# Two-layer attention and expert kernel: expert tiles unrolled, a ring of twelve token tiles, the second bias as bf16 rows, projections and last norm moved within the tiles

## Chip, cores and metric

One core of one Trainium2 chip runs the kernel. The metric is the device time of one execution in microseconds (us), the median of three runs.

## What is computed

Two layers act on 2 x 1024 tokens of 128 features, all float32. Each layer normalises x, then adds an attention branch and a feed-forward branch of the normalised x. The change touches the expert parts of both feed-forward branches and the end of the second layer's attention branch:

```
# layer 0, routed feed-forward (no bias)
one_hot = one_hot(argmax(xf @ gate_w + gate_b), E)
h = gelu(einsum('td,edh->teh', xf, w1), approximate=True)
y = einsum('teh,ehd->ted', h, w2)
out = einsum('te,ted->td', one_hot, y)
# layer 1, attention branch: its end
out = Z.reshape(b, s, 128) @ Wo.T + x
out = (out - mean) / sqrt(var + 1e-5) * gamma + beta
# layer 1, routed feed-forward, with biases b1 and b2
h = gelu(einsum('td,edf->etf', x, w1) + b1[:, None, :], approximate=False)
y = einsum('etf,efd->etd', h, w2) + b2[:, None, :]
out = y[expert of t, t] * score[t]
x = x + attention branch + feed-forward branch
```

## The kernel before

The five engines have an instruction stream each, and semaphores order them. Layer 0 runs its splat and multi-head attention first (to 464 us in the trace), then its expert tiles, tag `m0` (to 521 us). Layer 1 runs projections and a windowed attention (to 930 us), then its expert tiles, tag `m1` (to 1002 us), and the tail.

**Expert tiles.** Tokens are sorted by expert into 24 tiles of 128 (`MTILES`). Let n be a tile's number within its layer. For each tile SP loads the sorted tokens into a ring `xs` of `XR` = 6 tiles (`load_tile`, L523). PE works in steps (`expert_tiles`, L1366): step n issues `turned(n+1)` (transposition, L1375), `hidden(n)` (first product, L1381) and `results(n-1)` (second product, L1391). For `m1` a product of `ones[0:1]` with one row of `b2_row` adds the bias (L1395); its address comes from a register that PE loads from `tile_expert`.

The class `TileCopies` (L343) has the three copies of a tile. `transposed` moves the turned tokens out of PSUM. `weights` copies the 128x1024 (`m1`: 128x1028) weights of the tile's expert from `wall` into the ring `wcur`, at an address from `value_load`. `results` moves the second product to `ys`. DVE makes these copies in all of `m0`, and in `m1` from tile 10. Before tile 10 of `m1` ACT makes them, between its gelus (`gelus`, L968). POOL sends every result to DRAM with an indirect DMA (`send_results`, L615).

The first 4 tiles of `m0` and the first 10 of `m1` are written out (`LOOP_FROM`). The following 18 and 12 stand in engine loops of six tiles a turn (`tile_loop`, L137), and the last two are written out again.

**Projection and last norm.** `project` (L1565) puts the four `Wo` products of the windowed attention behind steps 6 to 9 of `m1` on PE. DVE adds the residual to each and takes statistics (`projected`, L2021, and `ln_stats`, L1593). Only after the last of them does DVE take over the tile copies. When all tiles are done, ACT takes a square root (`norm`, L804), DVE the reciprocal (`ln_scales`, L1610), both apply the norm to half the tokens each, and DVE multiplies by gamma and adds to `x_tok` (L2038, L2039):

```
        ln_scales(2)
        ln_apply(xn_tok, tmp_tok, 2, "attn1_done")
        chain(dve.tensor_tensor(xn_tok[:], xn_tok[:], row(rows["L1_attn_gamma"][:]), ALU.mult), st)
        chain(dve.tensor_tensor(x_tok[:], x_tok[:], xn_tok[:], ALU.add), st)
```

Then four chunks of gathered expert results are added, 16 operations in all (L2044), and each chunk is stored by SP.

Of the kernel before, what the change touches and what calls it, by code (L numbers as in the profile page):

```python
# [34 lines left out]
P = 128  # L35
# [44 lines left out]
XR = 2 * ER  # L80
# [3 lines left out]
LOOP_FROM = {"m0": 4, "m1": 10}  # L84
EW = HID + FT * D
# [78 lines left out]
def build(nc, ctx, a, out):  # L164
# [33 lines left out]
    warm = sb("first_root", [P, 1])  # L198
    lnb = sb("first_norm_columns", [P, B, 8, MT])
# [134 lines left out]
    b2_row = sb("b2_row", [1, E * D])  # L334

# [7 lines left out]
    class TileCopies:  # L343
# [46 lines left out]
    def _(sp):  # L390
# [128 lines left out]
        def expert_tiles(tag, dst):  # L519
# [3 lines left out]
            def load_tile(turn, u):  # L523
                if not (isinstance(turn, int) and turn * XR + u < XR):

                    sp.wait_ge(sem(f"tile_ys_stored{u % ER}"), (turn * 2 + (u - XR) // ER + 1) * 16)
# [5 lines left out]
            with sp.Fori(n0 // XR, (n0 + MTILES) // XR - 1) as turn:  # L532
# [12 lines left out]
        load(b2_row[:], a["L1_ffn_b2"].rearrange("(o e) d -> o (e d)", o=1), "w_l1")  # L545
# [34 lines left out]
    def _(pool):  # L580
# [3 lines left out]
        pool.memset(eps_sq[:], LN_EPS * LN_EPS)  # L584
        pool.memset(eps[:], LN_EPS).then_inc(sem("consts_ready"), 1)
# [29 lines left out]
        def send_results(tag):  # L615
# [55 lines left out]

        def store_max(X):
# [5 lines left out]
        for X in range(HALVES):  # L678
# [115 lines left out]
    def _(act):  # L794
# [97 lines left out]
        act.wait_ge(sem("wg_norm2"), 1)  # L892
# [52 lines left out]
        for c in range(NCH):  # L945
            cs = slice(c * CH, (c + 1) * CH)
            act.wait_ge(sem("d2_in_psum"), c + 1)
            act.activation(gaussT[:, cs], ps[0:S, c, :], ACT.Relu, bias=scol[:, 4:5]).then_inc(sem("d2_ready"), 1)
            act.wait_ge(sem("d2_ready"), c + 1)
            act.activation(gaussT[:, cs], gaussT[:, cs], ACT.Exp, scale=scol[:, 3:4]).then_inc(sem("gauss_exp"), 1)  # L950
            act.wait_ge(sem("gauss_exp"), c + 1)
# [16 lines left out]
        def gelus(tag, func, copies=None):  # L968
# [17 lines left out]
            tile_loop(act, step, tag)  # L986
# [104 lines left out]
        norm(2, xn_tok, tmp_tok)  # L1091
# [3 lines left out]
    def _(pe):  # L1095
# [38 lines left out]
        def v_products(c):  # L1134
# [6 lines left out]
            if c == 2:  # L1141
                pe.wait_ge(sem("gate1_w_ready"), 1)
# [199 lines left out]
        for b in range(B):  # L1342
# [18 lines left out]
        m.then_inc(sem("splat_in_psum"), 1)  # L1361
# [4 lines left out]
        def expert_tiles(tag, between=None):  # L1366
# [18 lines left out]
            def results(turn, u):  # L1385
# [26 lines left out]
            tile_loop(pe, step, tag)  # L1412
# [42 lines left out]
        pe.wait_ge(sem("w_l1"), 6 * 16)  # L1455
# [123 lines left out]

        expert_tiles("m1", between=project)  # L1580
# [3 lines left out]
    def _(dve):  # L1584
# [110 lines left out]
        dve.tensor_reduce(wgs[:, 0:1], wgn[:], AX, ALU.add).then_inc(sem("wg_norm2"), 1)  # L1695
# [3 lines left out]
        dve.tensor_scalar(wgn[:], wg[:], wgs[:, 3:4], None, ALU.mult).then_inc(sem("wgn_ready"), 1)  # L1699
        dve.wait_ge(sem("gate1_w_in_psum"), 1)  # L1700
        dve.tensor_copy(wgT[:], ps[0:16, 7, 0:E]).then_inc(sem("wgT_ready"), 1)
        dve.wait_ge(sem("gate1_w_in_psum"), 2)
        dve.tensor_copy(wv_gate[:, D:D + E], ps[:, 7, 0:E]).then_inc(sem("gate1_w_ready"), 1)
# [129 lines left out]
        for b in range(B):  # L1833
            dve.wait_ge(sem("xg_in_psum"), b + 1)
            dve.tensor_copy(xg[:, b, :], ps[:, b, 0:S]).then_inc(sem("xg_ready"), 1)
        for b in range(B):
            dve.wait_ge(sem("gv_in_psum"), b + 1)
            dve.tensor_copy(gvT[:, b, :], ps[:, 2 + b, 0:S]).then_inc(sem("gv_ready"), 1)
        for b in range(B):
            dve.wait_ge(sem("gvw_in_psum"), b + 1)  # L1840
            dve.tensor_copy(gvw[:, b, 0:D], ps[0:S, 4 + b, 0:D]).then_inc(sem("gvw_ready"), 1)
        dve.wait_ge(sem("splat_in_psum"), 1)
# [13 lines left out]
        def tile_copies(copies, n0, start, tag):  # L1856

            def step(turn, u, first=False, last=False):
# [11 lines left out]
            tile_loop(dve, step, tag)  # L1870
# [159 lines left out]

        n = FIRST_TILE["m1"] + LOOP_FROM["m1"]
# [53 lines left out]
```

## Time and profile before

| | us |
|---|---|
| median of 3 runs (lowest, highest) | 1016.2 (1015.6, 1017.97) |
| the profiled execution, its own time | 1019.31 |
| its span, first to last instruction | 1017.6 |
| mean granted TensorE clock | 0.938 |
| busy: PE, DVE, ACT, POOL | 909.2, 802.7, 612.2, 435.2 |

The profiled execution is 3.1 us above the median, and 1.7 us of its time lie outside the span. Rows of a timeline give the start, the busy time and what was done, and in square brackets how long the engine was idle before and what released it. A row "x8" merges eight instructions. A granted clock of 1.00 is 2.4 GHz, and 0.50 is 1.2 GHz.

### The profile page before, as it was taken

The page shows a single profiled execution, that of the slowest core. Times are in us where ns is not written, and L with a number is a line of the kernel's source. Part 1 is how long each engine was busy: PE and PEld are TensorE (multiplying, and loading weights), DVE is VectorE, ACT ScalarE, POOL GpSimd, SP SyncE. Part 2 cuts the span into 40 slices and gives each one's busy share as a digit, 9 for nine tenths or more (in the row PEclk, how much of TensorE's full clock was granted, in tenths as well). Part 3 has the DMA queues.
Part 4 walks back from the last instruction along what each step waited for, and adds up shares of the span by engine and source line. Part 5 has one row for each costly group of instructions (what it writes and reads, how often), then busy time and mean ns, then how long its engine had stood idle before and what let it go on. Part 6 is the DMA issues. An engine that isn't in the chain of part 4 may idle for free.

```text
span 1017.6 us, 21986 instructions
## 1 busy us (share of the span) xinstructions
PE 909.2 (89%) x8032; PEld 457.9 (45%) x8033; DVE 802.7 (79%) x1644; ACT 612.2 (60%) x936; POOL 435.2 (43%) x681
## 2 busy tenths in 40 slices
PE   4559999999999999988948999999999999997993
PEld 2212222222222221857945455555555555555883
DVE  6589999999999991634665898889999899985345
ACT  6207777777777779461226566566666666656743
POOL 3042120000100005052531499997877778784332
PEclk9659999999999999976988999999999999998987
DMA  4334712021130000511236111110000000000113
GB/s 119 106 104 75 153 45 71 3 70 37 36 76 10 2 1 2 166 37 37 65 107 186 32 36 36 36 30 23 27 23 28 22 28 23 27 20 12 45 45 102
DMA packets 70619, 53.55 MB, mean 53 GB/s; under 512 B 8533, under 2 KB 64837, under 8 KB 70518
## 3 DMA queue, kind: packets, MB, share of 16 engines
q1 hardware_dynamic: 67445, 46.73, 17.5%
q0 software_dynamic: 3072, 5.48, 1.7%
q8 instruction: 63, 1.03, 0.4%
q14 instruction: 39, 0.31, 0.1%
HBM read 38.21 MB, written 13.69 MB: 51 GB/s over the span
## 4 chain that ended last, share of the span: by engine, by line
PE 71%; DVE 11%; POOL 6%; ACT 5%; issue 4%; DMA 2%; SPq 1%; DVEq 0%; ACTq 0%; POOLq 0%
PE ps L1229 12%; PE ps L1213 11%; PE ps L1180 9%; PE ps L1548 8%; PE ps L1511 8%; PE ps L1381 4%; PE ps L1391 4%; PE ps L1524 3%; PE ps L1499 3%; DVE mx_halves L1721 3%; PE ps L1532 2%; POOL arena L762 1%; DVE z_and_den L2005 1%; POOL arena L744 1%; ACT arena L920 1%
## 5 line engine op out<-in xcount | busy, mean ns | idle before, releaser
L1721 DVE TENSOR_REDUCE mx_halves<-ps 128x1 f32<-128x512 f32 x512 | 329.8, 686 | 23.7 <-PE ps L1180 18.7
L920 ACT ACTIVATE arena<-ps 128x1024 f32<-128x1024 f32 x256 | 248.1, 1021 | 109.7 <-PE ps L1213 109.6
L1968 DVE TENSOR_REDUCE key_max<-ps 128x64 f32<-128x1024 f32 x128 | 156.6, 1224 | 27.6 <-PE ps L1511 20.3
L1229 PE MATMUL ps<-arena 128*32 128x512 f32 x1024 | 137.0, 607 | 0.6 <-ACT arena L920 0.6
L1053 ACT ACTIVATE arena<-ps 128x1024 f32<-128x1024 f32 x128 | 131.1, 1024 | 10.6 <-PE ps L1532 8.6
L1213 PE MATMUL ps<-arena 123*128 123x512 bf16 x512 | 135.6, 386 | 0.3
L1511 PE MATMUL ps<-arena 64*128 64x256 f32 x1024 | 132.9, 379 | 1.0 <-POOL arena L744 1.0
L1180 PE MATMUL ps<-arena 48*128 48x512 bf16 x512 | 105.0, 407 | 25.8 <-DVE mx_halves L1721 21.0
L1062 ACT ACTIVATE xnT_and_red<-ps 128x256 f32<-128x256 f32 x128 | 49.2, 384 | 130.1 <-DVE xnT_and_red L1997 127.5
L667 POOL CAST max_parts<-neg_max 128x16 bf16<-128x16 f32 x16 | 3.1, 193 | 260.6 <-DVE neg_max L1710 247.0
L1180 PEld LDWEIGHTS ps<-arena 48*128 48x128 bf16 x512 | 24.7, 93 | 181.7 <-DVE mx_halves L1721 168.0
L1511 PEld LDWEIGHTS ps<-arena 64*128 64x128 f32 x1024 | 98.4, 188 | 10.3 <-ACT arena L1045 2.0
L619 POOL DMA_INDIRECT m_results<-arena x48 | 52.0, 1082 | 82.7 <-DVE arena L1876 62.8
L762 POOL TENSOR_TENSOR arena<-xnT_and_red 128x512 f32<-128x512 f32 x64 | 81.2, 1268 | 6.2 <-ACT xnT_and_red L1062 6.2
L1548 PE MATMUL ps<-arena 128*32 128x256 f32 x1024 | 80.8, 386 | 2.6 <-ACT xnT_and_red L1062 2.1
L1548 PE MATMUL ps<-arena,quad_rows 128*32 128x256 f32 x1024 | 81.0, 381 | 0.0
L744 POOL TENSOR_TENSOR arena<-arena 128x512 f32<-128x512 f32 x64 | 69.2, 1082 | 17.2 <-DVE arena L1926 17.2
L1213 PEld LDWEIGHTS ps<-arena 123*128 123x128 bf16 x512 | 39.0, 98 | 70.0 <-ACT arena L920 33.7
L752 POOL TENSOR_TENSOR arena<-arena,quad_rows 128x256 f32<-128x256 f32 x64 | 46.8, 732 | 51.5 <-PE ps L1548 47.6
L1045 ACT ACTIVATE arena<-arena,head_columns 128x256 f32<-128x256 f32 x128 | 63.0, 499 | 0.1
L1381 PE MATMUL ps<-arena 128*128 128x128 f32 x384 | 56.1, 293 | 4.0 <-DVE arena L1876 2.6
L1532 PE MATMUL ps<-spread_max,block_max_parts 64*128 64x512 bf16 x256 | 49.3, 380 | 11.4 <-DVE block_max_parts L1984 11.4
(297 smaller groups left out, 1298.3 us busy)
## 6 DMA issues: line engine op xcount, KB each, us to landing
arena<-v_padded SPq DMA_DIRECT2D x128, 64.0 KB
arena<-in_L_ffn_w SPq DMA_DIRECT2D x2, 2048.0 KB, 9.6
arena<-in_L_ffn_w SPq DMA_DIRECT2D x16, 256.0 KB, 6.0
m_tokens_sorted<-xnT_and_red SPq DMA_DIRECT2D x2, 1548.0 KB, 16.1
arena<-m_tokens_sorted SPq DMA_DIRECT2D x48, 64.5 KB, 1.8
arena<-q_parts SPq DMA_DIRECT2D x32, 96.0 KB
arena<-q_parts SPq DMA_DIRECT2D x80, 32.0 KB
arena<-k_parts SPq DMA_DIRECT2D x24, 96.0 KB
```

The costliest lines, as they stand in the source:

```text
L744: pool.tensor_tensor(qk[:, p % PRING], q.unsqueeze(3).broadcast_to([P, B, TB, W]), kw, ALU.mult) \
L762: chain(pool.tensor_tensor(sum8, of[:, :, 0:8], of[:, :, 8:16], ALU.add), st)
L920: act.activation(probs[:, k % 2, 2 * pair:2 * pair + 2, :], ps[:, 2 * pair:2 * pair + 2, :], ACT.Exp, scale=SCALE) \
L1053: act.activation(wprobs[:, n % 2].rearrange("p g s j -> p (g s j)"), ps[:, 2 * (n % SRING):2 * (n % SRING) + 2, :].rearrange("p a n -> p ( ...
L1180: pe.matmul(ps[:, MX + (r + half) % MXN, :], Qs[side, slot, (qh * HG + h) * CH + q * P:(qh * HG + h) * CH + (q + 1) * P], keys[side, slot, ...
L1213: mm = pe.matmul(ps[:, SC + h, :], Ks[0:SK, slot, h * T + m * P:h * T + (m + 1) * P], Qs[0:SK, slot, (qh * HG + h) * CH:(qh * HG + h + 1) ...
L1229: mm = pe.matmul(ps[32 * h:32 * h + 32, YB, :], Vg[:, G % RING, m, h, :], probs[:, n % 2, h, :], start=m == 0, stop=m == MT - 1)
L1381: m = pe.matmul(ps[:, 1 + u % ER, f * P:(f + 1) * P], wcur[:, u % ER, f * P:(f + 1) * P], xsT[:, u % ER, :], start=True, stop=True)
L1511: mm = pe.matmul(ps[:, 2 * (n % SRING) + x, g2 * TB * W:(g2 + 1) * TB * W], kdiag[side, c % 2, i, g2 * HG * WIN:(g2 + 1) * HG * WIN], qk[s ...
L1548: mm = pe.matmul(ps[32 * g:32 * g + 32, SUMS, part * TB * W:(part + 1) * TB * W], lhs, wprobs[:, n % 2, g].rearrange("p s j -> p (s j)"), ...
L1721: dve.tensor_reduce(mxh[:, X % 2, i % 2, i // 2:i // 2 + 1], ps[:, MX + r % MXN, :], AX, ALU.max, negate=True).then_inc(sem("ring_taken"), 1)
L1968: dve.tensor_reduce(cmax[:, n % 2].rearrange("p (g s) -> p g s", s=TB), ps[:, t:t + 2, :].rearrange("p a (g s j) -> p (a g) s j", s=TB, j= ...
```

## The change

- `tile_loop` writes its steps out in both layers. SP's loop of tile loads is written out too.
- The ring of token tiles has twelve places. `hid` moves behind `ys`, and its space now reaches into that of `vT`; the layer 0 buffers behind move up.
- `b2` is loaded early, split by POOL into three bf16 parts in the middle of layer 0's attention, and moved by three DMAs to three partitions. PE adds the bias with one bf16 product of three rows.
- `project` follows steps 4 to 7.
- POOL computes 1/std as a power, between its sends of tiles 8 and 9 of `m1`. DVE applies the norm and gamma and adds to `x_tok` with two operations a token tile, behind the result copies of steps 10 to 21: two token tiles in every third step, one in the others. ACT has no part in it any more.
- Some semaphores are merged, with the same waits.

```
-XR = 2 * ER
+XR = 4 * ER
+PROJECT_FROM = 4
+NORM_TILES = (2, 1, 1) * 4
...
-def tile_loop(eng, step, tag):
-    lo, hi = FIRST_TILE[tag] + LOOP_FROM[tag], FIRST_TILE[tag] + MTILES - 2
-    assert (hi - lo) % XR == 0
-    with eng.Fori(lo // XR, lo // XR + (hi - lo) // XR) as turn:
-        for u in range(lo % XR, lo % XR + XR):
-            step(turn, u)
+def tile_loop(step, tag):
+    for n in range(FIRST_TILE[tag] + LOOP_FROM[tag], FIRST_TILE[tag] + MTILES - 2):
+        step(n // XR, n % XR)
...
-            with sp.Fori(n0 // XR, (n0 + MTILES) // XR - 1) as turn:
+            for turn in range(n0 // XR, (n0 + MTILES) // XR - 1):
...
             for n in range(FIRST_TILE[tag], FIRST_TILE[tag] + MTILES):
                 send(n // XR, n % XR)
+                if n == FIRST_TILE["m1"] + LOOP_FROM["m1"] - 2:
+                    pool.wait_ge(sem("ln_var"), B + 2 + B)
+                    chain(pool.tensor_scalar(col[:, 3, :], col[:, 3, :], 1.0 / D, LN_EPS, ALU.mult, ALU.add), st)
+                    pool.tensor_tensor(col[:, 3, :], col[:, 3, :], minus_half[:], ALU.pow).then_inc(sem("ln_scale"), 1)
...
+        def split_b2():
+            pool.wait_ge(sem("b2_in"), 16)
+            chain(pool.tensor_copy(b2_part[:, 0], b2_row[:]), st)
+            chain(pool.tensor_tensor(b2_rest[:], b2_row[:], b2_part[:, 0], ALU.subtract), st)
+            chain(pool.tensor_copy(b2_part[:, 1], b2_rest[:]), st)
+            chain(pool.tensor_tensor(b2_part[:, 2], b2_rest[:], b2_part[:, 1], ALU.subtract), st)
+            for i in range(SPLITS):
+                pool.dma_start(b2_rows[i:i + 1], b2_part[:, i]).then_inc(sem("b2_rows_in"), 16)
...
+            if X == 2 + B:
+                split_b2()
...
         gelus("m1", ACT.Gelu, TileCopies(act, "m1", lambda o, i: act.activation(o, i, ACT.Copy)))
-        norm(2, xn_tok, tmp_tok)
...
-                    m = pe.matmul(ps[:, 4 + s, 0:D], ones[0:1, :], b2_row[:, bass.ds(e * D, D)],
+                    m = pe.matmul(ps[:, 4 + s, 0:D], ones_bf[0:SPLITS, :], b2_rows[:, bass.ds(e * D, D)],
                                   start=False, stop=True)
...
-            c = n - (LOOP_FROM["m1"] - NCH)
+            c = n - PROJECT_FROM
...
-            if c > 0:
+            if 0 < c < NCH:
                 pe.wait_ge(sem("wo_taken"), c)
-            if c >= 0:
+            if 0 <= c < NCH:
...
+        pe.wait_ge(sem("b2_rows_in"), SPLITS * 16)
         expert_tiles("m1", between=project)
...
                 if not first:
                     copies.results(turn, u - 1)
+                if beside is not None:
+                    beside(turn * XR + u - n0 - start)
...
+        def add_normed(i):
+            if i == 0:
+                dve.wait_ge(sem("ln_scale"), B + 2 + B)
+            if i < len(NORM_TILES):
+                first = sum(NORM_TILES[:i])
+                for t in range(first, first + NORM_TILES[i]):
+                    chain(dve.scalar_tensor_tensor(tmp_tok[:, t, :], tmp_tok[:, t, :], col[:, 0, t:t + 1],
+                                                   rows["L1_attn_gamma"][:], ALU.add, ALU.mult), st)
+                    dve.scalar_tensor_tensor(x_tok[:, t, :], tmp_tok[:, t, :], col[:, 3, t:t + 1], x_tok[:, t, :],
+                                             ALU.mult, ALU.add).then_inc(sem("attn1_added"), 1)
...
-        tile_copies(TileCopies(dve, "m1", times_one), FIRST_TILE["m1"], LOOP_FROM["m1"], "m1")
-        ln_scales(2)
-        ln_apply(xn_tok, tmp_tok, 2, "attn1_done")
-        chain(dve.tensor_tensor(xn_tok[:], xn_tok[:], row(rows["L1_attn_gamma"][:]), ALU.mult), st)
-        chain(dve.tensor_tensor(x_tok[:], x_tok[:], xn_tok[:], ALU.add), st)
+        tile_copies(TileCopies(dve, "m1", times_one), FIRST_TILE["m1"], LOOP_FROM["m1"], "m1", beside=add_normed)
+        dve.wait_ge(sem("attn1_added"), NT)
```

**DVE, one step of the `m1` loop before.** L356 is `weights` with its register work, L1876 the copies (128x1028 the weights, 128x128 transposed tokens or results).

```order
L1876 TENSOR_SCALAR arena<-arena 128x1028
L1876 TENSOR_SCALAR arena<-ps 128x128 [waits tile_ys_stored2,tile_ys_in_psum]
L361 REGISTER_ALU
L1876 TENSOR_SCALAR arena<-ps 128x128 [waits tile_xsT_in_psum]
L356 ISA
L356 TENSOR_LOAD tile_expert
L356 ISA x2
L1876 ISA
L1876 TENSOR_SCALAR arena<-arena 128x1028
```

**The same place now**, a step with one token tile of the norm.

```order
L1899 TENSOR_SCALAR arena<-arena 128x1028
L1899 TENSOR_SCALAR arena<-ps 128x128 [waits tile_ys_stored1,tile_ys_in_psum]
L2061 SCALAR_TENSOR_TENSOR tmp_tok<-tmp_tok,columns,row_L_attn_gamma 128x128
L2063 SCALAR_TENSOR_TENSOR x_tok<-tmp_tok,columns,x_tok 128x128 [waits dve_chain]
L1899 TENSOR_SCALAR arena<-ps 128x128 [waits tile_xsT_in_psum]
L360 TENSOR_LOAD tile_expert
L360 ISA x2
L1899 ISA
L1899 TENSOR_SCALAR arena<-arena 128x1028
```

The two norm operations stand between the result copy and the next transposed copy, and two register instructions are gone.

**PE, the end of step 4 of `m1` now.** Before, the row of the bias was `L1395 MATMUL ps<-b_row,ones 128x128`, and the first projection stood two steps later.

```order
L1411 MATMUL ps<-arena 128x128 [waits tile_ys_ready,tile_h_ready]
L1411 MATMUL ps<-arena 128x128 x3
L1414 TENSOR_LOAD tile_expert
L1414 ISA x2
L1415 ISA
L1415 MATMUL ps<-b_part_rows,ones_bf 128x128
L1595 MATMUL ps<-w_Wo,z_and_den 128x128 [waits zT_ready]
L1595 MATMUL ps<-w_Wo,z_and_den 128x128 x3
L1395 MATMUL ps<-ident,arena 128x128 [waits tile_xsT_ready,tile_xs_in6]
```

The projection now delays `turned(6)` instead of `turned(8)`; the register load before the bias stays.

## Rows read from the trace of the kernel before

**Rows 1.** Busy time by stretch: PE, PEld, DVE, ACT, POOL; PE clock, DMA share, GB/s.

```profile
486.00:517.80 31.80, 30.89 (x264) 29.54 (x263) 21.22 (x46) 9.59 (x16) 17.39 (x16) 1.00 0.21 61
...
961.00:974.00 13.00, 11.29 (x63) 9.92 (x63) 6.39 (x21) 3.43 (x12) 2.80 (x4) 0.74 0.13 36
974.00:998.00 24.00, 24.00 (x187) 21.59 (x185) 12.99 (x28) 11.44 (x40) 10.68 (x10) 1.00 0.16 45
```

**Rows 2.** Timeline of PE, written-out tiles of `m1`: steps 4 and 6.

```profile
942.25 0.33 PE L1375 MATMUL ps<-ident,arena 128*128 128x128 f32 x1
...
944.30 0.48 PE L1395 MATMUL ps<-b_row,ones 1*128 x2
944.71 0.33 PE L1375 MATMUL ps<-ident,arena 128*128 128x128 f32 x1
...
949.63 1.16 PE L1575 MATMUL ps<-w_Wo,z_and_den 128*128 128x128 f32 x8
950.63 0.27 PE L1375 MATMUL ps<-ident,arena 128*128 128x128 f32 x1
```

**Rows 3.** Timeline of ACT, the same stretch: result and transposed copy, two steps.

```profile
942.77 0.46 ACT L1090 ACTIVATE arena<-ps 128x128 f32<-128x128 f32 x2
...
945.22 0.46 ACT L1090 ACTIVATE arena<-ps 128x128 f32<-128x128 f32 x2
```

**Rows 4.** Timeline of PE from step 10 of `m1`.

```profile
960.82 0.27 PE L1375 MATMUL ps<-ident,arena 128*128 128x128 f32 x1
...
973.29 0.33 PE L1375 MATMUL ps<-ident,arena 128*128 128x128 f32 x1
...
980.84 1.06 PE L1381 MATMUL ps<-arena 128*128 128x128 f32 x8
...
995.44 0.33 PE L1375 MATMUL ps<-ident,arena 128*128 128x128 f32 x1
```

**Rows 5.** Timeline of DVE, taking over the copies, and one later step.

```profile
963.65 0.29 DVE L1876 TENSOR_SCALAR arena<-ps 128x128 f32<-128x128 f32 x1
...
965.68 0.71 DVE L1876 TENSOR_SCALAR arena<-arena 128x1028 f32 x1
...
978.32 0.55 DVE L1876 TENSOR_SCALAR arena<-ps 128x128 f32<-128x128 f32 x2 [0.66 <-PE ps L1395]
979.42 0.92 DVE L1876 TENSOR_SCALAR arena<-arena 128x1028 f32 x1 [0.55 <-issue]
```

**Rows 6.** Timeline of PE, the count products of layer 0's routing.

```profile
433.20 1.05 PE L1311 MATMUL ps<-chosen,ones_bf 128*128 128x128 bf16 x16
```

**Rows 7.** Timeline of PE in `m0`: the transpositions of tiles 4, 5 and 23.

```profile
476.86 0.27 PE L1375 MATMUL ps<-ident,arena 128*128 128x128 f32 x1
...
478.76 0.27 PE L1375 MATMUL ps<-ident,arena 128*128 128x128 f32 x1
...
515.75 0.27 PE L1375 MATMUL ps<-ident,arena 128*128 128x128 f32 x1
```

**Rows 8.** Timeline of the tail; the chain's piece for layer 0's gather.

```profile
1002.47 0.96 POOL L619 DMA_INDIRECT m_results<-arena  x1 [0.54 <-DVE arena L1876]
1004.80 2.04 SPq L392 DMA_DIRECT2D z_and_den<-m_results  x4
1010.54 4.29 DVE L2044 SCALAR_TENSOR_TENSOR x_tok<-z_and_den,score,x_tok 128x128 f32<-128x128 f32 x16
...
525.55 2.71 DMA tmp_tok<-m_results
```

**Rows 9.** The page's groups by line, POOL: busy, mean ns, idle before.

```profile
L667 POOL CAST max_parts<-neg_max 128x16 bf16<-128x16 f32 x16 | 3.1, 193 | 260.6 <-DVE neg_max L1710 247.0
L762 POOL TENSOR_TENSOR arena<-xnT_and_red 128x512 f32<-128x512 f32 x64 | 81.2, 1268 | 6.2 <-ACT xnT_and_red L1062 6.2
```

**Rows 10.** Timeline of POOL and DVE behind `m0`.

```profile
521.74 2.44 POOL L619 DMA_INDIRECT m_results<-arena  x1 [0.30 <-issue]
523.38 2.29 DVE L1885 TENSOR_TENSOR x_tok<-x_tok,arena 128x2048 f32<-128x2048 f32 x1
```

More of the change, by code:

```diff
@@ L198, in build @@
     warm = sb("first_root", [P, 1])
+    minus_half = sb("minus_half", [P, NT])
     lnb = sb("first_norm_columns", [P, B, 8, MT])
@@ L334, in build @@
     b2_row = sb("b2_row", [1, E * D])
+    b2_rest = sb("b2_rest", [1, E * D])
+    b2_part = sb("b2_part", [1, SPLITS, E * D], BF16)
+    b2_rows = sb("b2_part_rows", [SPLITS, E * D], BF16)
     xs_d = {tag: dram(f"{tag}_tokens_sorted", (MTILES * P, DI)) for tag in FIRST_TILE}
@@ L367, in results @@
             if not (isinstance(n, int) and n < ER):
-                self.eng.wait_ge(sem(f"tile_ys_stored{s}"), (turn * 2 + u // ER) * 16)
+                self.eng.wait_ge(sem(f"tile_ys_stored{s}"), (turn * (XR // ER) + u // ER) * 16)
             self.copy(ys[:, s, :], ps[:, 4 + s, 0:D]).then_inc(sem("tile_ys_ready"), 1)
@@ L401, in _ @@
         load(w_redT[:], a["w_red_T"], "wg_in")
+        load(b2_row[:], a["L1_ffn_b2"].rearrange("(o e) d -> o (e d)", o=1), "b2_in")
         for name, t in sqd.items():
@@ L524, in load_tile @@
                 if not (isinstance(turn, int) and turn * XR + u < XR):
-                    sp.wait_ge(sem(f"tile_ys_stored{u % ER}"), (turn * 2 + (u - XR) // ER + 1) * 16)
+                    sp.wait_ge(sem(f"tile_ys_stored{u % ER}"), (turn * (XR // ER) + (u - XR) // ER + 1) * 16)
                 load(xs[:, u % XR, :], xs_d[tag][bass.ds((turn * XR + u - n0) * P, P), :], f"tile_xs_in{u % XR}")
@@ L947, in _ @@
             act.wait_ge(sem("d2_in_psum"), c + 1)
[L948 to L951, printed above, removed]
+            act.activation(gaussT[:, cs], ps[0:S, c, :], ACT.Relu, bias=scol[:, 4:5]).then_inc(sem("gauss_steps"), 1)
+            act.wait_ge(sem("gauss_steps"), 2 * c + 1)
+            act.activation(gaussT[:, cs], gaussT[:, cs], ACT.Exp, scale=scol[:, 3:4]).then_inc(sem("gauss_steps"), 1)
+            act.wait_ge(sem("gauss_steps"), 2 * c + 2)
             act.activation(gaussT[:, cs], gaussT[:, cs], ACT.Copy, scale=splat_amp[:]).then_inc(sem("gaussT_ready"), 1)
@@ L985, in gelus @@
                 step(n // XR, n % XR, copying=copies is not None)
-            tile_loop(act, step, tag)
+            tile_loop(step, tag)
             for n in range(n0 + MTILES - 2, n0 + MTILES):
@@ L1411, in expert_tiles @@
                     between(n - n0)
-            tile_loop(pe, step, tag)
+            tile_loop(step, tag)
             for n in range(n0 + MTILES - 2, n0 + MTILES):
@@ L1453, in values_and_gate @@
             m.then_inc(sem("v1_in_psum"), 1)
[L1455 removed]
+        pe.wait_ge(sem("w_l1"), 5 * 16)
         turn_xn1(0)
@@ L1694, in _ @@
         chain(dve.tensor_tensor(wgn[:], wg[:], wg[:], ALU.mult), st)
-        dve.tensor_reduce(wgs[:, 0:1], wgn[:], AX, ALU.add).then_inc(sem("wg_norm2"), 1)
+        dve.tensor_reduce(wgs[:, 0:1], wgn[:], AX, ALU.add).then_inc(sem("gate1_w_steps"), 1)
         dve.wait_ge(sem("wg_norm"), 1)
@@ L1854, in _, with tile_copies @@
         dve.wait_ge(sem("splat_taken"), 1)
-        def tile_copies(copies, n0, start, tag):
+        def tile_copies(copies, n0, start, tag, beside=None):
             def step(turn, u, first=False, last=False):
@@ L1869, in tile_copies @@
                 step(n // XR, n % XR, first=n == n0)
-            tile_loop(dve, step, tag)
+            tile_loop(step, tag)
             for n in range(n0 + MTILES - 2, n0 + MTILES):
```

49 lines of the change are left out of this document (25 added, 24 removed).

## Prediction

> **What bounds the kernel now.** I read the busy table by stretches first, then the timelines of PE, ACT and DVE in the expert tiles of both layers, and last the chain of waits through the tail. Everything else (attention of both layers) keeps its instructions, so only three places can move the time.
>
> In the second layer's tiles PE sets the pace where nothing disturbs it. Between 974 and 998 us it is busy all of 24.00 us at full clock while DVE is busy 12.99 [rows 1]. One step takes 944.71 - 942.25 = 2.46 us [rows 2]. In the written-out steps 0 to 9 ACT is just as full: its cycle of copies and gelu is 945.22 - 942.77 = 2.45 us with no idle time in the rows [rows 3]. So PE and ACT bind together there, and PE alone from step 10.
>
> The exception is the change of hands at tile 10. DVE is busy with the last projection's statistics and makes its first copy at 963.65 [rows 5], though PE had issued that tile's transposition at 960.82 [rows 4]. PE stops, and in 961 to 974 us the granted clock is 0.74 on average [rows 1]. From 960.82 to 973.29 three steps pass in 12.47 us, 4.16 each, where 3 x 2.46 = 7.4 would do [rows 4]: 5.1 us are lost.
>
> In the tail DVE sets the end. The gathered results are asked for at 1004.80. In layer 0 the same gather landed its first chunk 2.71 us after issue, which would be 1007.5 here. The final additions start only at 1010.54 [rows 8], because the norm stands ahead of them.
>
> **The change part by part**, against the profiled execution (span 1017.6 us, own time 1019.3).
>
> *Bias product.* Its two passes take 944.71 - 944.30 = 0.41 us of a step [rows 2]. One bf16 pass should take at least the 1.05 / 16 = 0.07 us of short bf16 products [rows 6], and at most half of the present time, 0.20, if the load of a few rows into a full array is what costs. The register load before it stays. I take 0.18, near the upper end, since the row at hand is a product of one row that had its weights loaded late; that saves 0.23 and makes PE's step 2.23 us. In steps 0 to 9 ACT's 2.45 us hide most of it. Only the four steps with a projection, which add 950.63 - 949.63 = 1.00 us of PE work [rows 2], give it back: 4 x 0.23 = 0.9, and some 0.03 in each of the six others. **-1.1 us** (bounds -0.3 and -1.6).
>
> *Projections two steps earlier.* The same 16 products move ahead by 2 x 2.46 = 4.9 us, and so does DVE's last statistic, to about 958, ahead of PE's `turned(11)` at 959.7. The stall of 5.1 us and its slow clock go: **-5.1** (bounds -5.1 and, if some other wait takes its place, -2). What could be late next is POOL's power: it follows the send of tile 8, which starts at about 959.6 and takes 0.96 [rows 8]. A POOL operation on 16 columns takes 0.193 us [rows 9]; a power is shown by no row, so from 0.19 up to the 1.27 us of a 512-column operation [rows 9]. With 0.5 the scale is there at 961.8, where DVE first needs it at about 962. I cost it at nothing, and at 1.3 us it would cost 0.6.
>
> *Norm within steps 10 to 21.* DVE's final additions, the same kind of operation, take 4.29 / 16 = 0.27 us [rows 8]. A token tile of the norm is one that is waited for, 0.33, and one that is not, 0.27: 0.60 us. There are 16, so 9.6 us of DVE work go under the tiles. Is there room? Before, the result copy starts at 978.32, the weights of that step are in at 979.42 + 0.92 = 980.34, and PE needs them at 980.84 [rows 4, 5]: 0.50 us of room. The shorter bias takes 0.23 of it. The two register instructions that go from each step give back an estimated 0.15 of the 0.55 us that DVE waits for issue. Part of the norm, about 0.2, runs while the address is loaded. So a step with one token tile fits (0.60 against 0.62) and one with two is late by 0.6. Where the weight copy takes 0.71 instead of 0.92 [rows 5], a step has 0.2 more; I take 0.4 for each of the four steps with two. The twelve steps from `turned(11)` to `turned(23)` then take 12 x 2.23 + 4 x 0.4 = 28.4 us, against 995.44 - 960.82 = 34.6 [rows 4]: **-6.2, the -5.1 of the stall among it, so -1.1 more** (bounds -2.7, if all fits, and +4.5, if each norm operation is paid in full: 9.6 less the 5.1 above). Two more steps without norm: **-0.5**.
>
> *Tail.* The gather is asked for 1004.80 - 1002.47 = 2.33 us behind POOL's last send, as before [rows 8]. The additions can start when the first chunk has landed, 5.0 us behind that send, and not 8.1. The 4.29 us of additions and the stores follow as before. The difference is 1010.54 - 1007.5 = **-3.0**. If the four chunks land together only, the last 2 us later, it is -1; nothing makes it longer, since ACT's and DVE's old parts of the norm are gone. Bounds -1 and -3.5.
>
> *Loops written out, ring of twelve.* In the first layer 18 steps take 515.75 - 478.76 = 37.0 us, 2.055 each; the written-out step before them took 478.76 - 476.86 = 1.90 [rows 7]. DVE's register work and the jump of each turn go. The upper bound is 18 x 0.155 = 2.8 us, the lower none, since the POOL sends that lengthen every third weight copy stay. I take half: **-1.5**. In the second layer PE hides the jumps. The longer ring only lets loads run earlier; PE is busy 30.89 of 31.80 us from 486 on [rows 1], so all its waits there, for loads or copies, are 0.9 us.
>
> *Costed at nothing.* The split of `b2` is four POOL operations of 1024 elements, at most 2 x 1.27 us each [rows 9], and three DMA issues of about 1 us: 13 us. POOL idles 260.6 us before 16 instructions of that stretch, 16 us each [rows 9]. Were that cover gone, up to 3 us would show once. The early load of `b2` is one of SP's 21 first issues, and SP waits for data afterwards. Merged semaphores have the same waits.
>
> Sum: -1.1 - 5.1 - 1.1 - 0.5 - 3.0 - 1.5 = **-12.3 us**: 1007.0 for the profiled execution. Its own time stands 3.1 us above the median; from the median of 1016.2 the same sum gives **1003.9 us**.
>
> **Rivals.** *DVE pays for the norm because of POOL.* POOL's send runs 0.96 us in every step, and begins right behind the result copy, where the norm operations now stand. The row of 521.74 shows that such a send, begun under a DVE operation with two inputs in SBUF, took 2.44 us and not 0.96. The next such DVE operation, though, took 2.29 us beside the send's end, no longer than alone [rows 10]. So POOL waits for DVE and the rows show no DVE wait. If DVE waits too, each of the twelve steps has up to 0.96 us more, less nothing, since the room is used up: 11.5 at most, 10 with some steps missed. The time is then 1003.9 + 10 = 1013.9. The Trainium skill, "SBUF — State Buffer", section "Who interferes with whom", says that a DVE instruction with two SBUF inputs and a GpSimd instruction that reads SBUF exclude each other, and that whichever comes second waits in full. By that rule this rival would be the forecast wherever POOL's send starts first. The trace agrees for POOL waiting and does not show DVE waiting.
>
> *The stall at tile 10 stays.* POOL's power takes several microseconds, or the send of tile 8 comes late, and DVE stands at `ln_scale` with two tiles' copies queued behind it. PE then stops as it does now and the clock falls. The gain of the move is lost but the rest stays: 1003.9 + 5 = 1008.9.
>
> *Slower than before: PE's clock falls and stays down.* In 961 to 974 us PE was idle 1.7 of 13 us, and a step took 4.16 us [rows 1, 4]. If DVE's longer steps leave PE idle like that in each step, all twelve take that long: 12 x (4.16 - 2.23) = 23.2 us more, less the 1.6 of lateness already counted, so 1003.9 + 21.6 = 1025.5. It turns into a loss from seven such steps on (7 x 1.93 = 13.5). Against it: in the first layer PE is idle 0.9 of 31.8 us with a clock of 1.00 throughout [rows 1], and the lateness that I expect is 1.6 of 28.4.
>
> *The written-out code does nothing*, and the bias is hidden everywhere: 1003.9 + 1.5 + 1.1 = 1006.5; and the reverse, first layer and norm at their best bounds, gives 1003.9 - 1.3 - 1.6 = 1001.0. Both are inside the forecast's range.
>
> **How the numbers follow.** Forecast with these two variants: 0.77. Stall stays: 0.10. DVE pays: 0.08, mostly between 1008 and 1014. Clock: 0.03. No gain for a cause that I do not see: 0.02. The range goes from 999.5 (1001.0, less 0.5 each for the best bounds of bias and tail, and 0.5 for the scatter of the runs) to 1009.5, which takes in the stall rival. A measurement of this kernel can tell about 0.2%, 2 us. Faster by more than that 0.95, within 0.01, slower 0.04.
>
> **What would show it.** Right: transpositions of `m1` from tile 11 to 23 spaced 2.2 to 2.3 us with every third near 2.6; no idle PE and a clock of 1.00 in 955 to 990 us; the bias row near 0.2 us; final additions that wait for the gathered results and start 5.0 us behind POOL's last send; first-layer steps below 2.0. Wrong: norm operations on DVE far longer than 0.3 us beside a send; a DVE wait for `ln_scale`; PE at the lower clock after tile 10; steps 0 to 9 shorter than ACT's 2.45 us, which would mean that ACT was never full.

## The result, and the profile after

| | before | changed |
|---|---|---|
| median of 11 runs each, one chip (lowest, highest), us | 1017.63 (1012.83, 1023.0) | 1011.25 (1008.19, 1013.31) |
| profiled execution, its own time / span, us | 1019.31 / 1017.6 | 1012.57 / 1010.8 |

The ratio is 0.9926, with an interval from 0.9907 to 0.9946: 7.5 us faster (5.5 to 9.5), where 12.3 were forecast. The two medians differ by 6.4 us, inside that interval. The median of 1011.25 us lies above the forecast of 1003.9 and above the upper end of its range, 1009.5. The spans of the two profiled executions differ by 6.8 us. Cut at the transpositions (`turned`) of the two layers, as in the prediction, they compare like this:

| stretch | before | changed | difference | forecast |
|---|---|---|---|---|
| start to `turned(5)` of `m0` | 478.76 | 479.30 | +0.5 | 0 |
| `m0`, `turned(5)` to `turned(23)` | 36.99 | 34.62 | -2.4 | -1.5 |
| to `turned(0)` of `m1` | 413.87 | 414.24 | +0.4 | 0 |
| `m1`, `turned(0)` to `turned(11)` | 31.20 | 29.83 | -1.4 | -1.1 |
| `m1`, `turned(11)` to `turned(23)` | 34.62 | 34.07 | -0.6 | -6.2 |
| to PE's end | 6.42 | 5.95 | -0.5 | -0.5 |
| PE's end to the end of the span | 15.74 | 12.8 | -3.0 | -3.0 |

One stretch is 5.6 us off. The other parts of the sum gained 1.1 us more than forecast, and two stretches whose instructions hardly changed took 0.9 us more. The windows of the changed kernel say where to look (columns: the stretch and its length, busy time of PE, PE's weight loads, DVE, ACT and POOL, PE's clock, DMA share, GB/s):

```profile
core 0: us, PE busy (x) PEld busy (x) DVE busy (x) ACT busy (x) POOL busy (x), PEclk, DMA share, GB/s
961.00:974.00 13.00, 9.81 (x66) 8.93 (x67) 7.42 (x23) 3.62 (x13) 6.83 (x5) 0.87 0.12 35
974.00:995.00 21.00, 19.80 (x157) 17.59 (x157) 16.82 (x48) 10.07 (x36) 7.99 (x10) 1.00 0.11 34
```

In 961 to 974 us PE idles 3.2 of 13 us at a clock of 0.87; before it idled 1.7 there at 0.74 [rows 1]. A stall at tile 10 is thus back, or still there. PE's timeline of the changed kernel shows its shape:

```profile
960.28 0.33 PE L1395 MATMUL ps<-ident,arena 128*128 128x128 f32 x1
961.34 1.13 PE L1401 MATMUL ps<-arena 128*128 128x128 f32 x8 [0.73 <-DVE arena L1899]
962.31 1.06 PE L1411 MATMUL ps<-arena 128*128 128x128 f32 x8
963.30 0.23 PE L1415 MATMUL ps<-b_part_rows,ones_bf 3*128 x1
965.77 0.30 PE L1395 MATMUL ps<-ident,arena 128*128 128x128 f32 x1 [2.25 <-DVE arena L1899]
966.67 1.82 PE L1401 MATMUL ps<-arena 128*128 128x128 f32 x8 [0.60 <-DVE arena L1899]
968.28 1.91 PE L1411 MATMUL ps<-arena 128*128 128x128 f32 x8
970.12 0.28 PE L1415 MATMUL ps<-b_part_rows,ones_bf 3*128 x1
970.34 0.33 PE L1395 MATMUL ps<-ident,arena 128*128 128x128 f32 x1
```

`turned(12)` to `turned(13)` takes 965.77 - 960.28 = 5.49 us and the next step 4.57, where an undisturbed one takes 2.20. PE waits 2.25 us for DVE, and after it the two groups of eight products last 1.82 and 1.91 us instead of 1.13 and 1.06: the granted clock in 968.3 to 970.2 us is 0.50, which is 1.2 GHz. DVE's timeline in the same place:

```profile
956.17 0.17 DVE L1628 SCALAR_TENSOR_TENSOR columns<-columns 128x16 f32<-128x16 f32 x1
959.70 0.29 DVE L1899 TENSOR_SCALAR arena<-ps 128x128 f32<-128x128 f32 x1 [3.35 <-ACT arena L1111]
960.46 0.74 DVE L1899 TENSOR_SCALAR arena<-arena 128x1028 f32 x1 [0.46 <-issue]
961.12 0.28 DVE L1899 TENSOR_SCALAR arena<-ps 128x128 f32<-128x128 f32 x1
964.03 0.35 DVE L2061 SCALAR_TENSOR_TENSOR tmp_tok<-tmp_tok,columns,row_L_attn_gamma 128x128 f32<-128x128 f32 x1 [2.64 <-POOL columns L635]
...
965.34 0.28 DVE L1899 TENSOR_SCALAR arena<-ps 128x128 f32<-128x128 f32 x1
965.82 0.70 DVE L1899 TENSOR_SCALAR arena<-arena 128x1028 f32 x1 [0.20 <-issue]
```

The statistics now end at 956.17 + 0.17 and DVE stands idle 3.35 us for ACT's last copy, so the projections are no longer late. Its first copies, in step 10, are those of tile 11. But the first norm operation waits 2.64 us for POOL, and the copy of the next tile's turned tokens stands behind it and three more norm operations, at 965.34. POOL's timeline gives the reason:

```profile
959.42 0.97 POOL L624 DMA_INDIRECT m_results<-arena  x1 [1.35 <-ACT arena L1111]
960.43 0.21 POOL L634 TENSOR_SCALAR columns<-columns 128x16 f32<-128x16 f32 x1
960.72 3.28 POOL L635 TENSOR_TENSOR columns<-columns,minus_half 128x16 f32<-128x16 f32 x1
964.20 1.11 POOL L624 DMA_INDIRECT m_results<-arena  x1 [0.20 <-issue]
```

The multiplication and addition on the same 16 columns take 0.21 us, near the 0.19 of the prediction; the power, for which it took 0.5, takes **3.28 us**. It ends at 964.00, DVE starts at 964.03.

The tail answers to [rows 8]: POOL's last send, then the gather's issue, then the final additions.

```profile
998.62 0.97 POOL L624 DMA_INDIRECT m_results<-arena  x1 [0.53 <-DVE arena L1899]
...
1000.94 2.02 SPq L396 DMA_DIRECT2D z_and_den<-m_results  x4
1003.76 4.32 DVE L2076 SCALAR_TENSOR_TENSOR x_tok<-z_and_den,score,x_tok 128x128 f32<-128x128 f32 x16 [5.42 <-DMA z_and_den<-m_results]
```

The additions wait for the gathered results and start 5.1 us behind the last send; 5.0 was forecast, and it had been 8.1.

### The profile page after: what moved, and what is told of

It reads as the page before. It is cut to its first block, busy times and chain, and to the rows that moved or that the text cites. A ratio compares the mean times of both kernels' runs of the same rounds, so it can differ in the third digit from the quotient of the medians.

```text
span 1010.8 us, 21699 instructions
## 1 busy us (share of the span) xinstructions
PE 905.0 (90%) x8008; PEld 455.0 (45%) x8008; DVE 801.4 (79%) x1663; ACT 607.2 (60%) x926; POOL 446.5 (44%) x691
## 3 DMA queue, kind: packets, MB, share of 16 engines
q8 instruction: 65, 1.06, 0.5%
## 4 chain that ended last, share of the span: by engine, by line
PE 71%; DVE 10%; POOL 7%; ACT 5%; issue 4%; DMA 2%; SPq 1%; DVEq 0%; ACTq 0%; POOLq 0%
PE ps L1249 12%; PE ps L1233 11%; PE ps L1200 9%; PE ps L1568 8%; PE ps L1531 8%; PE ps L1401 4%; PE ps L1411 4%; PE ps L1544 3%; PE ps L1519 3%; DVE mx_halves L1742 3%; PE ps L1552 2%; POOL arena L783 1%; DVE z_and_den L2028 1%; POOL arena L765 1%; ACT arena L941 1%
```

## Experiments

The theory, first in the expectations: POOL's power holds DVE, DVE's queued copies hold PE, and PE's clock falls in the gap, which together costs what the forecast had gained at tile 10. In addition each step with two token tiles of the norm is late. The rivals: the stall belongs to the change of hands from ACT to DVE and comes whatever the norm does; or the norm's work on DVE is paid for in every step. The first four kernels ran on one chip (before: median of 11 runs 1018.05), the last four on another (before: 23 runs, 1018.85). Line numbers are near those of the changed kernel, or of before where that is the base.

**norm_two_later**: the changed kernel with the norm in steps 12 to 23. The power stays where it is.

```
-                    beside(turn * XR + u - n0 - start)
+                    beside(turn * XR + u - n0 - start - 2)
...
-            if i < len(NORM_TILES):
+            if 0 <= i < len(NORM_TILES):
```

> Theory 1, POOL's power (3.28 us in the trace of the change) holds DVE and with it PE at the change of hands: with the norm in steps 12 to 23 DVE reaches ln_scale after POOL has set it, PE's wait before turned(13) goes, only the 0.7 us before hidden(11) stays, and turned(11) to turned(23) take about 29 us instead of 34.1; the whole is about 5 us faster than the change, 12 us (1.2%) faster than before. Theory 2, the change of hands itself costs the time (DVE waits for ACT's copy of tile 8, the clock falls): the stretch stays at 34 us and the time at 0.7% below before.

Measured: ratio 0.9897 (0.9869 to 0.9925), median 1008.05. `turned(11)` to `turned(23)` takes 29.54 us instead of 34.07. POOL and DVE at the change of hands:

```profile
959.58 3.27 POOL L635 TENSOR_TENSOR columns<-columns,minus_half 128x16 f32<-128x16 f32 x1
...
959.97 0.47 DVE L1899 TENSOR_SCALAR arena<-ps 128x128 f32<-128x128 f32 x2
960.36 0.68 DVE L1899 TENSOR_SCALAR arena<-arena 128x1028 f32 x1
...
964.82 0.34 DVE L2061 SCALAR_TENSOR_TENSOR tmp_tok<-tmp_tok,columns,row_L_attn_gamma 128x128 f32<-128x128 f32 x1
```

The power is as long as ever, DVE copies two tiles beside it, and the norm does not wait. The step after `turned(13)` takes 2.20 us; the one before it still 3.17. So of the 5.66 us lost in the two slow steps (5.49 + 4.57 - 2 x 2.20), 1.0 stays here and belongs to the change of hands, and 4.7 went with the norm. In the timelines of the changed kernel 4.2 of the 4.7 are the power's: 2.64 us of waiting, 1.6 us from the lower clock (the steps between starts 966.67, 968.28 and 970.12 are 1.61 and 1.84 instead of 0.89 and 0.99). The 0.5 left has room in the 0.64 us by which a step with two token tiles is late elsewhere, for the changed kernel had such a step here too.

Not all of that shows in the time, since the fourth step with two token tiles now lies behind `turned(23)`. There PE waits 1.00 us for DVE, and the way to PE's end takes 6.96 us instead of 5.95. From `turned(11)` to PE's end it is 36.5 instead of 40.0, 3.5 us less, and the ratios, 0.9897 and 0.9926, say 3 us, with overlapping intervals; 5 had been expected.

**one_a_step**: `norm_two_later`, but with one token tile in each of the twelve steps 12 to 23, and the last four behind the last result copy.

```
-NORM_TILES = (2, 1, 1) * 4
+NORM_TILES = (1,) * 12 + (4,)
...
         tile_copies(TileCopies(dve, "m1", times_one), ..., beside=add_normed)
+        add_normed(12)
```

> One token tile in each of the steps 12 to 23, the last four token tiles behind the last result copy. Theory 1, with a step of one token tile hidden in full (2.20 us in the change, and 2.84 for one with two): turned(11) to turned(23) take 12 x 2.20 + 0.7 = 27.1 us, and the four token tiles (2.4 us) lie in the 5.4 us in which DVE waits for the gathered results, so the whole is 2.6 us faster than norm_two_later, about 15 us (1.5%) faster than before. Rival: norm operations delay POOL's last send in the tail as layer 0's last send was delayed (2.44 us for 0.96), so that up to 1.5 us of it come back.

Measured: 0.9855 (0.9823 to 0.9887), median 1005.7, the fastest version of all. Every step behind the change of hands takes 2.20 or 2.21 us. The step of the change itself takes 3.16; PE's one idle time there, 0.73 us, ends at 961.00, and then PE is never idle where the changed kernel lost its time:

```profile
961.00:974.00 13.00, 13.00 (x107) 11.95 (x107) 9.26 (x26) 6.51 (x24) 8.69 (x7) 1.00 0.18 48
```

Its tail, with POOL's last send, the last of the eight norm operations behind the tiles, and SP's gather:

```profile
991.72 0.97 POOL L624 DMA_INDIRECT m_results<-arena  x1 [0.53 <-DVE arena L1899]
...
993.68 0.35 DVE L2063 SCALAR_TENSOR_TENSOR x_tok<-tmp_tok,columns,x_tok 128x128 f32<-128x128 f32 x1
994.02 2.02 SPq L396 DMA_DIRECT2D z_and_den<-m_results  x4
997.05 4.29 DVE L2077 SCALAR_TENSOR_TENSOR x_tok<-z_and_den,score,x_tok 128x128 f32<-128x128 f32 x16 [3.01 <-DMA z_and_den<-m_results]
```

They end as the gather is issued (994.03 and 994.02), and DVE still idles 3.01 us: four token tiles cost nothing there. The four late steps of `norm_two_later` cost 2.0 us up to `turned(23)` (29.54 against 27.50) and 1.0 behind it (6.96 against 5.96): 3.0 gained, where 2.6 had been expected. The rival that every norm operation is paid for falls, and so does the one of the expectation: POOL's last send takes 0.97 us beside the norm operations.

**old_norm**: the changed kernel with the norm of before, in the tail on ACT and DVE, and without POOL's power.

```
-                if n == FIRST_TILE["m1"] + LOOP_FROM["m1"] - 2:
-                    ... (wait, tensor_scalar, tensor_tensor with ALU.pow)
...
+        norm(2, xn_tok, tmp_tok)
...
-        tile_copies(TileCopies(dve, "m1", times_one), ..., beside=add_normed)
-        dve.wait_ge(sem("attn1_added"), NT)
+        tile_copies(TileCopies(dve, "m1", times_one), FIRST_TILE["m1"], LOOP_FROM["m1"], "m1")
+        ln_scales(2)
+        ln_apply(xn_tok, tmp_tok, 2, "attn1_done")
+        chain(dve.tensor_tensor(xn_tok[:], xn_tok[:], row(rows["L1_attn_gamma"][:]), ALU.mult), st)
+        chain(dve.tensor_tensor(x_tok[:], x_tok[:], xn_tok[:], ALU.add), st)
```

> The change with the norm of before (ACT and DVE after the last tile, no power, no norm in the steps), all else kept. Theory 1: turned(11) to turned(23) take 27.1 us, 7 less than in the change, and the tail is 3.0 us longer; the whole is 4 us faster than the change, 11.5 us (1.1%) faster than before. Theory 2: the stretch keeps 5 us of stall and the whole is 3 us slower than the change, 0.4% faster than before.

Measured: 0.9892 (0.9867 to 0.9917), median 1008.41. `turned(11)` to `turned(23)` takes 27.45 us, and PE's end to the end of the span 15.85. Against this kernel the norm within the tiles, as the change has it, costs 34.07 - 27.45 = 6.6 us and gives back 15.85 - 12.8 = 3.0: by the stages a loss of 3.6 us. The intervals of the two whole-kernel ratios overlap, so they alone don't show it. Done as in `one_a_step` it costs 0.1 and gives 2.9.

**pow_widths**: the changed kernel with, in four places of layer 0's attention, two powers and one multiplication on POOL over 1, 4, 16 and 64 columns of constants. Its output is not touched.

```
+            if X in (5, 7, 9, 11):
+                width = {5: 1, 7: 4, 9: 16, 11: 64}[X]
+                for k in range(2):
+                    chain(pool.tensor_tensor(pow_out[:, 0:width], pow_in[:, 0:width], pow_half[:, 0:width], ALU.pow), st)
+                chain(pool.tensor_tensor(pow_out[:, 0:width], pow_in[:, 0:width], pow_half[:, 0:width], ALU.mult), st)
```

> The change with extra operations on POOL in idle stretches of layer 0's attention: two powers and one product on 128x1, 128x4, 128x16, 128x64. If the power has a fixed price, all take near 3.3 us; if it is paid by the column, 128x1 takes near 0.3 to 0.4, 128x4 near 1, 128x64 near 12.5, while the product stays at 0.2 to 0.3.

It ran once, in 1015.36 us. POOL's timeline, where x2 merges the two powers:

```profile
174.92 1.25 POOL L718 TENSOR_TENSOR pow_out<-pow_in,pow_half 128x1 f32<-128x1 f32 x2
...
217.60 2.15 POOL L718 TENSOR_TENSOR pow_out<-pow_in,pow_half 128x4 f32<-128x4 f32 x2
...
260.32 5.92 POOL L718 TENSOR_TENSOR pow_out<-pow_in,pow_half 128x16 f32<-128x16 f32 x2
266.31 0.22 POOL L719 TENSOR_TENSOR pow_out<-pow_in,pow_half 128x16 f32<-128x16 f32 x1
303.03 21.21 POOL L718 TENSOR_TENSOR pow_out<-pow_in,pow_half 128x64 f32<-128x64 f32 x2
324.32 0.32 POOL L719 TENSOR_TENSOR pow_out<-pow_in,pow_half 128x64 f32<-128x64 f32 x1
```

One power takes 0.6, 1.1, 3.0 and 10.6 us: 0.45 us and 0.16 us for each column, (21.21 - 1.25) / 2 / 63. A multiplication of the same shapes takes 0.19 to 0.32. So 2.96 of the 3.28 us belong to the operation and not to its place between two sends. This second execution of the changed kernel's tiles shows the same stall: `turned(11)` to `turned(23)` takes 34.05 us.

**only_unrolled**: before, with the expert tiles and SP's loop written out. The ring keeps six places.

```
-    with eng.Fori(lo // XR, lo // XR + (hi - lo) // XR) as turn:
-        for u in range(lo % XR, lo % XR + XR):
-            step(turn, u)
+    for n in range(FIRST_TILE[tag] + LOOP_FROM[tag], FIRST_TILE[tag] + MTILES - 2):
+        step(n // XR, n % XR)
```

> The kernel before with the loops written out and the ring of six tiles kept. If the register work and the jumps of the loops are the cost, layer 0's 18 steps fall from 37.0 us to near the 34.6 of the change, and the whole is 2.4 us (0.2%) faster than before; if the ring of twelve gave that gain, they stay near 36.5. Layer 1's steady steps stay at 2.46 in both.

Measured: 0.9954 (0.9933 to 0.9975), median 1014.64. The 18 steps of `m0` take 34.79 us, as in the changed kernel (34.62), so the ring of twelve adds 0.2 at most. In `m1`, `turned(11)` to `turned(23)` takes 31.63 instead of 34.62, which I had not counted on. PE from `turned(12)`, first before, then here:

```profile
964.00 0.33 PE L1375 MATMUL ps<-ident,arena 128*128 128x128 f32 x1 [0.70 <-DVE arena L1876]
965.33 1.13 PE L1381 MATMUL ps<-arena 128*128 128x128 f32 x8 [1.01 <-DVE arena L1876]
966.30 1.81 PE L1391 MATMUL ps<-arena 128*128 128x128 f32 x8
```

```profile
962.09 0.30 PE L1372 MATMUL ps<-ident,arena 128*128 128x128 f32 x1 [1.03 <-DVE arena L1873]
963.25 1.13 PE L1378 MATMUL ps<-arena 128*128 128x128 f32 x8 [0.86 <-DVE arena L1873]
964.22 1.06 PE L1388 MATMUL ps<-arena 128*128 128x128 f32 x8
```

DVE is as late as before: it ends its statistics 2.7 us behind `turned(11)` in both. PE idles no less, 1.89 us here and 1.71 before. What is gone is the lower clock. Before, the granted clock is 0.57 in 965.3 to 973.3 us, and the two steps take 4.76 and 4.53 us; here it stays at 1.00, and they take 3.53 and 2.46. So some 3 us of the 5.1 lost before were the clock's, in this one pair of executions. Why it fell in one and not in the other stays open.

**only_project_4**: before, with the projections at tiles 4 to 7.

```
-            c = n - (LOOP_FROM["m1"] - NCH)
+            c = n - 4
...
-            if c > 0:
+            if 0 < c < NCH:
...
-            if c >= 0:
+            if 0 <= c < NCH:
```

> The kernel before with the four projections behind steps 4 to 7 and nothing else. If DVE's late statistics are the stall, the 5.1 us lost between turned(11) and turned(14) shrink to the 1 us that the change of hands leaves in norm_two_later, and the whole is 4 us (0.4%) faster. If the stall lies in the change of hands itself, it stays and the time with it.

Measured: 0.9969 (0.995 to 0.9988), 3.2 us faster (1.2 to 5.1). `turned(11)` to `turned(23)` takes 29.77 us, 4.85 less than before, 5.1 having been forecast for the stall; 0.25 of it is left, where 1 had been expected. In its profiled execution the way to `m1` and the first steps were 2.4 us longer than in that of before, with the same instructions. So the step of the forecast was right by itself. What the written-out code gained in `m1` is part of the same stall, so the two don't add: 12 steps of 2.46 us, 29.5, are the least for either.

**one_a_step_old_bias**: `one_a_step` with the bias as one row of fp32 again.

```
-                    m = pe.matmul(ps[:, 4 + s, 0:D], ones_bf[0:SPLITS, :], b2_rows[:, bass.ds(e * D, D)],
+                    m = pe.matmul(ps[:, 4 + s, 0:D], ones[0:1, :], b2_row[:, bass.ds(e * D, D)],
```

> one_a_step with the bias as the float32 product of one row on PE again. If PE's step sets the pace in all written-out steps, each takes 2.46 us and not 2.20, also in steps 0 to 9, and the whole is 18 to 20 steps x 0.26 = 5 us slower than one_a_step. If ACT held steps 0 to 9 at its own cycle, as was predicted, only steps 11 to 23 differ: 3.4 us plus 1 for the projections.

Measured: 0.9897 (0.9865 to 0.993), median 1009.91, against 0.9855 for `one_a_step` on the other chip. By stages of `m1` it is slower by 31.26 - 28.95 = 2.3 us (0.4 of it in the first three steps), 29.96 - 27.50 = 2.5 and 6.42 - 5.96 = 0.5. Every undisturbed step takes 2.46 again, steps 2 to 9 too:

```profile
934.15 0.48 PE L1415 MATMUL ps<-b_row,ones 1*128 x2
934.56 0.33 PE L1395 MATMUL ps<-ident,arena 128*128 128x128 f32 x1
```

The bias takes 934.56 - 934.15 = 0.41 us of PE. In the changed kernel it takes 938.73 - 938.57 = 0.16, here with ACT's copies beside it:

```profile
938.57 0.23 PE L1415 MATMUL ps<-b_part_rows,ones_bf 3*128 x1
938.73 0.33 PE L1395 MATMUL ps<-ident,arena 128*128 128x128 f32 x1
...
937.52 1.06 ACT L1111 ACTIVATE arena<-arena 128x1028 f32 x1 [0.35 <-issue]
...
939.80 1.09 ACT L1111 ACTIVATE arena<-arena 128x1028 f32 x1
```

ACT's weight copies are 2.28 us apart, not 2.45. ACT followed PE, and had room.

**hand_over_at_9**: `one_a_step` with the change of hands one tile earlier. Two more lines, not shown, keep the power behind the send of tile 8 and the norm in steps 12 to 23.

```
-LOOP_FROM = {"m0": 4, "m1": 10}
+LOOP_FROM = {"m0": 4, "m1": 9}
```

> one_a_step with DVE taking the tile copies over one step earlier (first tile 10 in place of 11). In one_a_step DVE stands idle 3.3 us for ACT's last result copy, then its first copy comes 1.7 us behind PE's transposition and one step takes 3.2 us instead of 2.2. With the earlier change of hands DVE is itself still busy until 956.3 and the transposition stands at 955.8: about 0.5 us of the 1.0 goes. If the 1.0 has another cause, nothing changes.

Measured: 0.9859 (0.9821 to 0.9897), median 1007.02. The gain of half a microsecond did not come: the slow step moved, 3.11 us between `turned(11)` and `turned(12)` instead of 3.16 one step later, and `turned(0)` to `turned(23)` takes 56.32 us against 56.45. About 0.9 us of the stall does belong to the change of hands itself: DVE cannot start before ACT's last copy, while PE runs dry. By these two executions its place does not matter.

## Why the prediction was wrong

*The step that failed* is in the working of the projections: "With 0.5 the scale is there at 961.8 ... I cost it at nothing, and at 1.3 us it would cost 0.6." The power took 3.28 us, the scale was there at 964.0, and DVE, which needed it at 961.4, waited 2.64 us. The wait cost 4.2 us of PE, and 4.7 with the step of two token tiles that met it, as `norm_two_later` showed. (The 961.8 of the quoted sentence is not the sum of its own rows either: 959.6 + 0.96 + 0.19 + 0.5 = 961.3.) Two errors stand behind it. The upper bound, 1.27 us, was that of an addition of 512 columns, and no bound for another operation: it held for `L634` (0.21) and not for `L635`. And the price of a late scale was taken as its lateness, though PE's clock fell in the gap and added 1.6. The rival "The stall at tile 10 stays" named exactly this chain, and stood at 0.10 with 1008.9. On a ratio of 0.9926 the base of the forecast, 1016.2, would become 1008.7: 1.4 us of what the median lies above the forecast are a base that measured 1017.63 in more runs.

Added up, `turned(11)` to `turned(23)` is 12 x 2.20 = 26.4 us, 4.7 for the wait and the step of two token tiles in it, 1.0 for the change of hands, 3 x 0.64 = 1.9 for the other three steps with two, and 0.1 for one step of 2.29: 34.1. The forecast of 28.4 had nothing for the wait and nothing for the change of hands.

*Stall, -5.1.* The move does what was said: 4.85 alone. In the changed kernel DVE is ready 3.35 us ahead of its first copy. The 1.0 us that the change of hands itself costs there was missed. That the clock made some 3 us of the old stall was counted in the 5.1, but not seen as something that a new gap would bring back.

*Norm within the steps.* A step with one token tile is hidden, as forecast. A step with two is late by 2.84 - 2.20 = 0.64, where 0.4 was taken: mis-sized by 0.24 in each of the three that stand by themselves. The working had 0.6 first, and took 0.4 for the faster weight copies. They were that fast in every step (0.70 us), but a token tile of the norm takes 0.65 us of DVE and not 0.60, which is 0.1 of the difference; the rest I cannot assign. The bound of +4.5 us was worked out wrongly: with each norm operation paid in full it is 12 x 2.23 + 9.6 - 12 x 2.46 = +6.8, since the stall of 5.1 had been taken off already. No chance hung on it.

*Bias.* The pass was sized well, 0.16 us for 0.18, a step of 2.20 for 2.23. The sentence "In steps 0 to 9 ACT's 2.45 us hide most of it" was wrong. From `turned(3)` to `turned(11)` the change took 21.47 us and before 23.49: all of 8 x 0.25. The forecast of -1.1 came out at -1.4 only because the first three steps happened to be 0.65 longer. Three ACT instructions without idle time in the rows looked full [rows 3], but a window of the kernel before counts it otherwise:

```profile
943.00:955.00 12.00, 12.00 (x97) 11.03 (x96) 2.31 (x7) 10.20 (x31) 4.72 (x5) 1.00 0.16 45
```

PE is busy 12.00 of 12 us, ACT 10.20.

*Tail and the last two steps*: -3.0 and -0.5 as forecast. *Loops written out*: -2.4 for -1.5, near the upper bound of 2.8. The sends by POOL that were to keep every third weight copy long do not: steps of `m0` now take 1.89 to 2.00.

*Costed at nothing*: the split of `b2` lies in layer 0's attention, ahead of `turned(5)` of `m0`. That stretch took 0.5 us more, and it varies by more: 477.1 to 479.5 us in the six traces with the split (`pow_widths`, which adds work there, left out), 478.2 to 478.8 in the three without.

*DVE pays because of POOL* (0.08) fell. In the changed kernel a norm operation beside a send and the send itself:

```profile
973.22 0.97 POOL L624 DMA_INDIRECT m_results<-arena  x1 [1.24 <-DVE arena L1899]
973.23 0.35 DVE L2063 SCALAR_TENSOR_TENSOR x_tok<-tmp_tok,columns,x_tok 128x128 f32<-128x128 f32 x1
```

0.35 us is also what such an operation takes at 993.68 in `one_a_step`, where POOL is idle, and this send takes the 0.97 of one without a norm operation beside it. The Trainium skill, "SBUF — State Buffer", section "Who interferes with whom", would have the second of them wait in full. For DVE as the second no row shows it. POOL's send at 964.20, begun while a norm operation ran until 964.38, took 1.11, which agrees. *The clock falls and stays down* did not happen: in 974 to 995 us it is 1.00.

## What to carry to other kernels

An operation that no row of the trace shows has no upper bound from rows of other operations: before it goes into a queue that others wait for, time it by itself, or put its first reader far enough behind it that a few microseconds do not matter. Here two steps of distance, with nothing else changed, gave back 3.5 us up to PE's end, and one small piece of work in each step plus the rest under the wait of the tail gave 3 more. A gap on PE can cost more than its length: ask what the clock does behind it. An engine is shown to be the bound by its busy share over many steps, not by a few rows without idle time.

## What the runs showed of the hardware

- A power on POOL takes 0.16 us for each column of 128 partitions, and some 0.45 us once: at 16 columns 14 times a multiplication (3.0 against 0.22 us), at 64 columns 33 times (10.6 against 0.32). In the changed kernel it took 3.28 us at 16 columns, and 3.27 or 3.28 in `norm_two_later`, `one_a_step` and `one_a_step_old_bias`. In all four it began some 0.5 us before the end of a weight copy of DVE (960.72 against 960.46 + 0.74 in the changed kernel). In `hand_over_at_9` it began while DVE stood idle, and took 2.95. No run tests whether that makes the 0.3 us.
- How long a stall on PE lasts depends on whether the clock falls in it. With PE idle for 1.7 to 1.9 us around `turned(12)`, it fell to 0.57 in the kernel before and stayed at 1.00 in `only_unrolled`: 12.47 against 9.49 us for three steps. Why is open.
- Part of the scatter between executions goes with PE's clock. The profiled executions of `one_a_step_old_bias` and `hand_over_at_9` are 411.2 and 411.7 us from `m0` to `m1`, seven others 413.9 to 415.5, and the same kernel, `one_a_step`, ran in 1001.1 to 1001.3 us twice and in 1005.55 to 1007.66 four times. Already in `m0` PE's slow clock behind the first tiles lasts longer in one than in the other: `turned(2)` to `turned(3)` takes 3.5 to 3.6 us in those seven and 2.54 to 2.58 in the two (`pow_widths`, with 413.1, lies between in this too: 3.07). The granted clock in 471 to 476 us is 0.54 in `one_a_step` and 0.79 in `hand_over_at_9`. The same instructions of layer 1's set-up, first in `one_a_step` and then in `hand_over_at_9`:

```profile
545.00:560.00 15.00, 10.17 (x46) 5.80 (x45) 7.93 (x25) 9.45 (x20) 4.66 (x5) 0.92 0.29 82
560.00:575.00 15.00, 12.70 (x105) 6.79 (x104) 11.08 (x31) 6.99 (x10) 3.83 (x5) 0.86 0.12 33
```

```profile
545.00:560.00 15.00, 11.78 (x52) 5.85 (x51) 8.22 (x30) 8.89 (x18) 4.81 (x5) 1.00 0.28 76
560.00:575.00 15.00, 11.98 (x144) 7.10 (x148) 13.08 (x35) 8.81 (x14) 5.39 (x6) 1.00 0.07 21
```

The granted clock is 0.92 and 0.86 in the one and 1.00 in the other, and PE has done 151 and 196 products by the end; `hand_over_at_9` came out of `m0` 1.5 us ahead. The whole way from `m0` to `m1` differs by 414.5 - 411.7 = 2.8 us. That the clock is what makes this difference is read from the two traces side by side, and no run tests it. Why the clock is granted differently in executions of equal work stays open; differences of whole-kernel medians below about 4 us between these versions rest on the stages, not on the medians.
